# The last block's MLP joined to the low-rank down product by a precomputed 49x768 matrix, with its layer norm folded into fc1

### What is the reference?

```python
e = gelu(ln(x, r_ln) @ r_in_w.T + r_in_b)                 # router, 512 wide
g = mean(e[:, 1:, :], axis=1, keepdims=True)
f = concat([e, broadcast(g, e.shape)], axis=-1)
h1 = gelu(f @ r_o1_w.T + r_o1_b)
h2 = gelu(h1 @ r_o2_w.T + r_o2_b)
bits, indices = hard decisions of (h2 @ r_o3_w.T + r_o3_b)
xa = ln(x, ln1)
o = attention(xa; 12 heads of 64) @ wo.T + bo
h = x + bits[:, :, 0:1] * o
ff = gelu(ln(h, ln2) @ fc1_w.T + fc1_b) @ fc2_w.T + fc2_b   # 48 wide
out = h + bits[:, :, 1:2] * ff
down = einsum('bnd,krd->bknr', out, lra_down)              # 3 ranks of 256
up = einsum('bknr,kdr->bknd', down, lra_up)
out = out + einsum('bknd,bnk->bnd', up, onehot(indices, 3))
```

### Which lines change?

The down product is begun from h itself. Since out = h + bit * ff, the product of fc2 (with its bias, 49 rows) and the down weights is computed once as `join` (49x768), its first half after the last graph layer's second product, its second half after the layer norm's transposes. At the end h is turned and multiplied by the down weights; fc1 stands inside that product, after four chunks, on the same turned h; the MLP's result, scaled by the node's bit, enters the same accumulation through `join`, and enters the output through fc2 as before. The norm of h is folded: the gain is multiplied into fc1 ahead of time (in the quantised block), two short rows of sums are made from gain and bias, and mean and root of the variance are applied to fc1's result.

The 16 one-column products with the router's mean, and the bias made of them, give way to 16 products whose right operand is the mean's column repeated 128 times. Fillers: 12 and 11 are taken out of the last block, and 7 become 1 in the first feed-forward block. GpSimd's sum of residual and bias waits for the normalised rows. Tests on the type of the head number are dropped, which changes no instruction.

```diff
--- before.py
+++ after.py
@@ -250,6 +250,11 @@
 
         again, twice = cell("again"), cell("twice")
 
+        fc1w = unit(U_RO1, "fc1", "p (c n) -> p c n", c=C)
+        fold_row = tk[0:1].rearrange("p a b -> p (a b)")[:, 0:2 * MLP]
+        fold_rows, mlp = att[:, 0, 0:2 * MLP], att[:, 1, 0:MLP + 1]
+        fc2T, join = h1[:, 0:C * (MLP + 1)], row1[0:MLP + 1, :]
+
         def col(name, i=None, n=1):
             lo, hi = COLS[name]
             return cols[:, lo:hi] if i is None else cols[:, lo + i:lo + i + n]
@@ -405,6 +410,7 @@
             def residual_bias(k, bias):
 
                 pool.wait_ge(s("residual"), k)
+                pool.wait_ge(s("xn_ready"), 2 * k + 2 if k < 6 else 2 * k)
                 pool.tensor_tensor(xb[:], x[:], bias, ALU.add).then_inc(s("xb_ready"), 1)
 
             def load_row(dst, name, n=D):
...
@@ -612,6 +615,12 @@
             copy(g3[:, 0:HID2], bank(2, HID2)).then_inc(s("l2_copied"), 1)
 
             nc.scalar.activation(cell("scrap"), mhalf[:], ACT.Exp)
+            act.wait_ge(s("mlp_ps"), 1)
+            copy(fold_row, bank(7, 2 * MLP, 0, 1)).then_inc(s("mlp_copied"), 1)
+            for c in range(C):
+                nc.scalar.activation(fc1w[:, c, :], fc1w[:, c, :], ACT.Copy, scale=col("ln2_g", c))
+            act.wait_ge(s("mlp_ps"), 2)
+            copy(fold_rows, bank(7, 2 * MLP, 2 * P)).then_inc(s("mlp_copied"), 1)
             act.wait_ge(s("bits_ps"), 1)
             copy(bitsT[:, 0:D // 2], bank(4, D // 4).bitcast(BF16)).then_inc(s("bitsT_ready"), 1)
             act.wait_ge(s("gated"), 1)
@@ -620,22 +629,32 @@
 
             part_T(7)
             part_T(8)
-
+            act.wait_ge(s("mlp_ps"), 3)
+            copy(fc2T, bank(7, C * (MLP + 1))).then_inc(s("mlp_copied"), 1)
+
+            def join_out(n):
+
+                lo, hi = HALVES[n]
+                act.wait_ge(s("mlp_ps"), 4 + n)
+                copy(join[:, lo:hi], ps[0:MLP + 1, 2 * WIN + lo:2 * WIN + hi]).then_inc(s("mlp_copied"), 1)
+
+            act.wait_ge(s("xb_ready"), 4)
+            join_out(0)
 
 
             nc.scalar.activation(cell("scrap"), mhalf[:], ACT.Gelu)
 
             affine_T("zhatT_ps", xT[:].rearrange("p c n -> p (c n)"), "r_ln", "xrT_ready")
             affine_T("zhatT_ps", g1, "ln1", "xaT_ready")
+            join_out(1)
             for f in range(4):
                 act.wait_ge(s("rin_ps"), f + 1)
                 nc.scalar.activation(h1[:, f * P:(f + 1) * P], bank(f % 2, P), ACT.Gelu, bias=col("r_in_b", f)) \
                     .then_inc(s("eT_ready"), 1)
-            act.wait_ge(s("ro1_bias"), 1)
             for f in range(4):
                 act.wait_ge(s("ro1_ps"), f + 1)
                 nc.scalar.activation(h1[:, 512 + f * P:512 + (f + 1) * P], bank(6 + f % 2, P), ACT.Gelu,
-                                     bias=cell("ro1_bias", 4)[:, f:f + 1]).then_inc(s("h1T_ready"), 1)
+                                     bias=col("r_o1_b", f)).then_inc(s("h1T_ready"), 1)
             for f in range(2):
                 act.wait_ge(s("ro2_ps"), f + 1)
                 nc.scalar.activation(h1[:, 1024 + f * P:1024 + (f + 1) * P], bank(f % 2, P), ACT.Gelu,
@@ -655,11 +674,15 @@
             for n, (lo, hi) in enumerate(((0, 4), (4, C))):
                 act.wait_ge(s("oT_ps"), n + 1)
                 copy(xT[0:AD, lo:hi, :], o_ps[0:AD, lo:hi, 0, :]).then_inc(s("o_even_ready"), 1)
-            affine_T("hhatT_ps", g2, "ln2", "xfT_ready")
-            act.wait_ge(s("fc1_ps"), 1)
-            nc.scalar.activation(zT[0:MLP, :], bank(3, P, 0, MLP), ACT.Gelu, bias=bias1[0:MLP, 1:2]) \
-                .then_inc(s("fc1_ready"), 1)
-            part_T(9)
+            nc.scalar.activation(cell("scrap"), mhalf[:], ACT.Gelu)
+            for n in (0, 2):
+                act.wait_ge(s("T_ps"), 25 + n)
+                copy(xT[:, 2 * n:2 * n + 2, :], bank((6, 7, 4)[n], 2 * P).rearrange("p (c n) -> p c n", n=P)) \
+                    .then_inc(s("T_outer_ready"), 1)
+            act.wait_ge(s("mlp_rows"), 1)
+            nc.scalar.activation(mlp[:, 0:MLP], mlp[:, 0:MLP], ACT.Gelu).then_inc(s("mlp_copied"), 1)
+            act.wait_ge(s("mlp_ps"), 7)
+            copy(zT[0:MLP + 1, :], bank(5, P, 2 * P, MLP + 1)).then_inc(s("mlp_copied"), 1)
             part_T(10)
 
 
...
@@ -1214,8 +1234,6 @@
             nc.vector.tensor_scalar(gmean, gmean, 1.0 / (P - 1), None, ALU.mult).then_inc(s("gmean_ready"), 1)
             dve.wait_ge(s("q_ps"), 1)
             biased_T(g2[:], 2 * WIN, col("bq")).then_inc(s("q_ready"), 1)
-            dve.wait_ge(s("ro1g_ps"), 1)
-            nc.vector.tensor_tensor(cell("ro1_bias", 4), bank(6, 4), col("r_o1_b"), ALU.add).then_inc(s("ro1_bias"), 1)
             dve.wait_ge(s("k_ps"), 1)
             biased_T(g3[:], 4 * WIN, col("bk")).then_inc(s("k_ready"), 1)
 
@@ -1257,17 +1275,31 @@
                 nc.vector.tensor_copy(xT[AD:P, lo:hi, :], o_ps[AD:P, lo:hi, 1, :]).then_inc(s("o_odd_ready"), 1)
             for n, (lo, hi) in enumerate(HALVES):
                 dve.wait_ge(s("wo_ps"), n + 1)
-                link(nc.vector.scalar_tensor_tensor(out=g1[:, lo:hi], in0=ps[:, 4 * WIN + lo:4 * WIN + hi],
-                                                    scalar=bit[:, 0:1], in1=g3[:, lo:hi], op0=ALU.mult, op1=ALU.add))
+                nc.vector.scalar_tensor_tensor(out=g1[:, lo:hi], in0=ps[:, 4 * WIN + lo:4 * WIN + hi],
+                                               scalar=bit[:, 0:1], in1=g3[:, lo:hi], op0=ALU.mult, op1=ALU.add) \
+                    .then_inc(s("h_res"), 1)
+                dve.wait_ge(s("h_res"), n + 1)
                 statistics(n, g1)
-            normalise(12, g4, g1, "hhat_ready")
-            affine_T("hhatT_ps", g2, "ln2", "xfT_ready")
-
-            for n, (lo, hi) in enumerate(HALVES):
-                dve.wait_ge(s("fc2_ps"), n + 1)
-                nc.vector.scalar_tensor_tensor(out=g3[:, lo:hi], in0=ps[:, lo:hi], scalar=bit[:, 1:2], in1=g1[:, lo:hi],
-                                               op0=ALU.mult, op1=ALU.add).then_inc(s("out_rows"), 1)
-            part_T(9)
+            link(nc.vector.bn_aggr(mv[:], stats[:].rearrange("p a b -> p (a b)")))
+            nc.vector.tensor_scalar(var[:], mv[:, 1:2], LN_EPS, None, ALU.add).then_inc(s("var_ready"), 1)
+            dve.wait_ge(s("T_ps"), 26)
+            nc.vector.tensor_copy(xT[:, 2:4, :], bank(7, 2 * P).rearrange("p (c n) -> p c n", n=P)) \
+                .then_inc(s("T_inner_ready"), 1)
+
+            shift = cell("mean_share")
+            dve.wait_ge(s("rstd_ready"), 12)
+            link(nc.vector.tensor_scalar(shift, mv[:, 0:1], rstd[:], -1.0, ALU.mult, ALU.mult))
+            dve.wait_ge(s("mlp_copied"), 2)
+            link(nc.vector.scalar_tensor_tensor(out=fold_rows[:, MLP:2 * MLP], in0=fold_rows[:, 0:MLP], scalar=shift,
+                                                in1=fold_rows[:, MLP:2 * MLP], op0=ALU.mult, op1=ALU.add))
+            dve.wait_ge(s("mlp_ps"), 6)
+            nc.vector.scalar_tensor_tensor(out=mlp[:, 0:MLP], in0=bank(5, MLP), scalar=rstd[:],
+                                           in1=fold_rows[:, MLP:2 * MLP], op0=ALU.mult, op1=ALU.add) \
+                .then_inc(s("mlp_rows"), 1)
+            link(nc.vector.tensor_copy(mlp[:, MLP:MLP + 1], bit[:, 1:2]))
+            dve.wait_ge(s("mlp_copied"), 6)
+            nc.vector.tensor_scalar(mlp[:, 0:MLP], mlp[:, 0:MLP], bit[:, 1:2], None, ALU.mult).then_inc(s("mlp_rows"), 1)
+            link(nc.vector.tensor_tensor(xb[:], x[:], g1[:], ALU.add))
 
             for k in range(3):
                 if k != 1:
@@ -1276,10 +1308,13 @@
                                                sel[:, k:k + 1], None, ALU.mult)
                 last.then_inc(s("rank_rows"), 1)
             part_T(10)
-            dve.wait_ge(S["xb_ready"], 5)
+            for n, (lo, hi) in enumerate(HALVES):
+                dve.wait_ge(s("mlp_ps"), 8 + n)
+                link(nc.vector.tensor_tensor(xb[:, lo:hi], ps[:, lo:hi], xb[:, lo:hi], ALU.add))
             for n, (lo, hi) in enumerate(HALVES):
                 dve.wait_ge(s("final_ps"), n + 1)
-                nc.vector.tensor_tensor(xb[:, lo:hi], ps[:, lo:hi], xb[:, lo:hi], ALU.add).then_inc(s("result_ready"), 1)
+                nc.vector.tensor_tensor(xb[:, lo:hi], ps[:, 2 * WIN + lo:2 * WIN + hi], xb[:, lo:hi], ALU.add) \
+                    .then_inc(s("result_ready"), 1)
 
 
 
@@ -1336,11 +1371,21 @@
                 if c == 2:
                     pe.wait_ge(s("T_inner_ready"), k)
 
-            def product(k, u, name, at, signal, biased=False):
+            def turn_fc2():
+
+                pe.wait_ge(s("in_fc2"), 16)
+                for c in range(C):
+                    last_ = tr(bank(7, MLP + 1, c * (MLP + 1)), row0[0:MLP + 1, c * P:(c + 1) * P],
+                               ident[0:MLP + 1, 0:MLP + 1])
+                last_.then_inc(s("mlp_ps"), 1)
+
+            def product(k, u, name, at, signal, biased=False, between=None):
 
```

(96 more changed lines are left out.)

### Where does the old version spend its time?

One profiled execution on the slowest core, in us unless ns is written; L12 is line 12 of the kernel. 1 busy time (PEld: TensorE's weight loads), 2 busy tenths in 40 slices (PEclk: granted clock), 3 DMA queues, 4 the chain that ended last, 5 costly groups with the idle time before them and its releaser, 6 DMA issues.

```text
span 391.8 us, 4106 instructions
## 1 busy us (share of the span) xinstructions
PE 358.7 (92%) x1564; PEld 231.0 (59%) x1564; DVE 185.1 (47%) x541; ACT 59.7 (15%) x132; POOL 43.9 (11%) x71
## 2 busy tenths in 40 slices
PE   7999999899999999889799998952997999999797
PEld 3666565657666565444465564621464999966454
DVE  4934636575484853685448435156514110172421
ACT  2012110111011110120022110110020201161310
POOL 5900000200000020400400003020202000000010
PEclk9999999999999999999899999885799696999999
DMA  8999999898826250899999968541047200000001
GB/s 297 414 413 429 422 419 423 331 357 303 315 81 243 72 251 5 348 414 403 415 387 418 422 243 324 223 164 79 15 151 273 100 2 0 2 1 2 0 0 40
DMA packets 10454, 90.10 MB, mean 230 GB/s; under 512 B 2147, under 2 KB 2787, under 8 KB 6339
## 3 DMA queue, kind: packets, MB, share of 16 engines
q1 hardware_dynamic: 8238, 84.91, 54.3%
q0 software_dynamic: 800, 3.54, 2.5%
q10 hardware_dynamic: 1396, 1.40, 1.1%
HBM read 89.45 MB, written 0.39 MB: 229 GB/s over the span
## 4 chain that ended last, share of the span: by engine, by line
PE 74%; issue 12%; DVE 10%; POOL 2%; ACT 1%; DVEq 0%; POOLq 0%
PE ps L1403 14%; PE ps L1369 13%; PE ps L1347 10%; PE ps L1685 8%; PE ps L1295 4%; PE ps L1391 3%; PE ps L1762 2%; PE ps L1432 2%; PE ps L1734 2%; PE ps L1470 2%; PE ps L1315 2%; POOL rstd L367 1%; DVE ring L833 1%; DVE xn L691 1%; PE ps L1703 1%
## 5 line engine op out<-in xcount | busy, mean ns | idle before, releaser
L1369 PE MATMUL ps<-ring,xT 128*128 128x512 f32 (+1 forms) x168 | 56.4, 486 | 0.0
L1403 PE MATMUL ps<-ring,h 128*128 128x512 f32 (+1 forms) x168 | 55.6, 486 | 0.0
L1403 PEld LDWEIGHTS ps<-ring,h 128*128 128x128 f32 x168 | 31.2, 190 | 21.9 <-issue 20.1
L1369 PEld LDWEIGHTS ps<-ring,xT 128*128 128x128 f32 x168 | 30.8, 191 | 19.5 <-issue 17.7
L1347 PE MATMUL ps<-ring,xT 128*128 128x512 f32 (+1 forms) x120 | 40.2, 492 | 0.1
L1347 PEld LDWEIGHTS ps<-ring,xT 128*128 128x128 f32 x120 | 22.8, 194 | 16.3 <-issue 15.0
L1295 PE MATMUL ps<-shiftm 128*128 128x512 bf16 x103 | 28.6, 432 | 2.1 <-POOL shiftm L385 2.1
L367 POOL TENSOR_TENSOR rstd<-var,mhalf 128x1 f32<-128x1 f32 x10 | 6.5, 646 | 186.2 <-DVE var L684 150.4
L742 DVE CUSTOM_DVE_ANT_0 g<-h,avec 128x768 f32<-128x768 f32 x9 | 8.6, 958 | 36.3 <-ACT h L491 24.8
L833 DVE TENSOR_SCALAR ring<-ring,idxb,ewb 128x128 bf16<-128x128 bf16 x99 | 22.5, 306 | 0.0
L491 ACT ACTIVATE xT<-ps 128x256 f32<-128x256 f32 (+2 forms) x22 | 8.7, 393 | 82.7 <-PE ps L1306 41.2
(11 more groups left out here) (333 smaller groups left out, 475.2 us busy)
## 6 DMA issues: line engine op xcount, KB each, us to landing
ring<-in_gat_w SPq DMA_DIRECT2D x15, 2304.0 KB, 11.2
avec<-in_gat_a SPq DMA_DIRECT2D x9, 768.0 KB, 8.5
ring<-in_l_w SPq DMA_DIRECT2D x3, 2304.0 KB, 34.0
ring<-in_gat_w SPq DMA_DIRECT2D x6, 384.0 KB, 5.8
ring<-in_l_w SPq DMA_DIRECT2D x2, 1152.0 KB, 6.5
ring<-in_l1f_w1a SPq DMA_DIRECT2D x1, 2304.0 KB, 21.4
ring<-in_l1f_w1b SPq DMA_DIRECT2D x1, 2304.0 KB, 26.0
ring<-in_l1f_w2a SPq DMA_DIRECT2D x1, 2304.0 KB, 32.0
```

The lines of the kernel that those rows point to most:

```text
L1369: last = mm(ps[:, at + lo:at + hi], xT[:, c, :], w[:, c, lo:hi], start=(c == 0), stop=(c == C - 1))
L1403: last = mm(ps[:, 4 * WIN + lo:4 * WIN + hi], h2[:, par * D + c * P:par * D + (c + 1) * P], w[:, c, lo:hi], start=False, stop=False)
```

### What were the times without the change?

| what | time or share |
|---|---|
| median of three runs | 398.16 us |
| profiled execution | 393.6 us |
| its span | 391.8 us |
| TensorE (PE) busy | 358.7 us, 92% |
| VectorE busy | 185.1 us, 47% |
| ScalarE busy | 59.7 us, 15% |
| TensorE on the chain that ended last | 74% of the span |
| end of the last graph layer's second product | 297.74 us |
| transposes of the last block's normalised rows | 302.31 to 303.04 us |
| end of the one-column products of r_o1 | 324.40 us |
| issue of the load of the down weights | 288.68 us |
| issue of the load of r_o1 and fc1 | 221.40 us |

### What was expected?

The prediction took TensorE to bound the whole last block. Its terms, 4.4 + 3.2 + 0.5 - 0.4, summed to 7.7 us gained, for a forecast of 390.5 us, range 386.5 to 395.

### Faster or slower?

Faster: a run takes 4.3% less time than it did.

The changed kernel took 380.0 us, the median of four runs (379.25 to 381.0), against 397.01 us of the kernel before beside it (395.05 to 398.86). The ratio is 0.9574 with a 95% interval of 0.9515 to 0.9632. The forecast of 390.5 us had the direction right and the size wrong: 17 us were gained, and its range ended at 386.5 us. The profiled execution took 379.25 us, its span is 377.5 us, 14.3 us less than the span before.

A forecast was written before the change was run, and what follows sets the result against it.

The forecast's parts named there:

- The end of the last block: Between the attention's output product and up: down starts 8.5 us earlier, some work returns to TensorE, up gains 4.4 us.
- The joined product and the turning of fc2: Ahead of r_in: the 49x768 product's last 2.7 us and turning fc2 delay r_in by about 3 us.
- The reason given: At r_in and wq: with TensorE kept busy in the norm, the half-clock stretch should vanish and return 2.6 us.
- The 16 one-column products given up: At the router's mean: sixteen full products save 0.5 us and should keep the clock, 2.7 us more.
- Six fillers less in the first feed-forward block: In the first block: six fewer filler matmuls may give 0.5 us.
- Folding the norm: The folding of the norm falls into an idle stretch and costs nothing.

The follow-up runs named there:

- the three small parts undone: Changed kernel with GpSimd's wait taken out, the router's one-column products put back and seven fillers in the first block again: median 392.96 us.
- the three small parts without it: Kernel before plus GpSimd's wait, the router's mean as full products and one filler in place of seven; no joined product, no fold: 383.96 us.
- one variant here: Changed kernel without GpSimd's wait for the normalised rows before its sum of residual and bias: 384.57 us.

### Why was the prediction wrong?

**The main cause of the gain was left out.** The sum had no term for the line by which GpSimd's sum of residual and bias waits for the normalised rows. That line alone, added to the kernel before, took it from 398.74 to 383.46 us, a ratio of 0.9633 (0.9566 to 0.9701), where the whole change has 0.9574 (0.9515 to 0.9632). Against the three shortest of the seven runs of the kernel before, 392.34 to 395.63 us, it is still 11.5 us. The prediction read only the last block and one set of fillers; the line acts in norms of earlier blocks, which the chain of waits showed with a normalisation of 1.97 us at 188.12 us and one of 1.96 us at 242.25 us, where others of the same shape took 0.48 us.

**The direct part of it is 3 us.** GpSimd began its sum, 1.79 us long, 0.06 us ahead of VectorE's normalisation, and VectorE stood until that operation was over: the two halves took 2.44 us instead of 0.87. In the trace before, two of three such norms are on the path, 1.5 us each; behind the third TensorE was still in its fillers. When the sum read another tile and took 0.33 us less, the normalisation became shorter by the same 0.33 us, so it is the running operation that holds VectorE up and not the tile x that both read. The Trainium skill, "SBUF — State Buffer", section "Who interferes with whom", says that VectorE and GpSimd share a pair of ports, that when VectorE runs in a mode which uses it whichever of the two issues first has the pair for its whole instruction while the other "fully blocks", and that a `tensor_scalar`, which the normalisation is, can enter such a mode. The trace agrees, with its 0.06 us of lead and its 1.6 us of delay; the mode itself no run here shows.

**The rest is TensorE's clock.** In the profile before, TensorE came back from the two held norms at its lower level, 1.2 GHz: six transposes and a short product behind the second stall took 1.10 and 2.70 us, without it 0.94 and 1.49, and the granted clock was 0.50 from 246 to 248 us. It need not: with the joined product left in and the three small parts undone, the same two stalls were followed by a clock of 1.00 and 0.99. Over the whole program every run of the kernel before for which the clock was recorded had a mean granted clock of 0.936 to 0.956, with times from 392.34 us (0.956) to 400.25 us (0.936); with the wait alone it was 0.973 to 0.977 in each of four runs, and so it was with the whole change. In the profiles the wait alone gains 10.9 us of span, 3.0 of them directly; of the other 7.9, 3.0 lie in the matmuls behind the two held norms and 4.1 at the router's products, far behind the last sum, all of them stretches at half clock that are gone or shorter. How a stall before 245 us brings a low clock at 304 us is not shown by any run: the idle stretch ahead of r_in was 6.5 us with the wait and without it, and the clock behind it was full in one profile and half in the other. That link stays open.

**The gains do not add up.** Without the wait the finished kernel took 384.57 us, only 4.6 more than with it, although the wait alone gives 11 to 15 us to the kernel before. Behind the first feed-forward block the profiles give the wait 11.3 us in the kernel before and 4.2 in the finished one. Of the 7.1 us that differ, 2.7 lie in r_in and wq, 1.4 in the router's and k products behind them and 1.7 behind the first held norm: places where the finished kernel kept full clock without the wait. In all five profiles that have the joined product, r_in and wq ran at full clock, which gives 13.6 us and not the 16.34 of before. What one part has already won back there, another cannot win again.

**The terms of the prediction held where they could be read.**

- The end of the last block, where norm and MLP no longer stand ahead of the down product, 4.4 us forecast: 4.5 us at the start of the up product, 4.25 at the end of the span.
- The joined product and the turning of fc2, 3 us of delay ahead of r_in, the router's first product, forecast: 6.84 us were gained ahead of it and 3.84 were left, so 3.0. In return r_in and wq took 13.6 instead of 16.34 us, 2.7 us against 2.6 forecast. The reason given, an idle TensorE in the norm, is only half right, since with the wait alone they took 13.63 us behind the same idle stretch.
- The 16 one-column products given up, 3.2 us forecast with the clock behind them: put back into the changed kernel they made the chain from r_in to wv 3.5 us longer, and the median went from 380.0 to 382.61 us. In all four profiles that have them the 120 passes behind them ran partly at half clock, 15.29 to 16.40 us.
- Six fillers less in the first feed-forward block, 0.5 us forecast: 0.92 us between the two profiles, both at full clock there.
- Folding the norm, no cost forecast: none can be seen in the chain of waits, where the quantised block starts and ends 6.84 us earlier.

So the failed step is the missing term, GpSimd's wait put at nothing: 5.9 us of the 14.3 us between the two profiles. The terms that were there measured 4.25 + 3.5 + 0.9 - 0.3 = 8.4 us, against the 7.7 us forecast. The remaining difference to 17 us lies in the kernel before: its profiled execution took 393.6 us at a mean clock of 0.952 and its median is 397.01, and other runs of it had clocks down to 0.936.

**What the joined product itself is worth** is small. With the three small parts undone and it alone left, the kernel took 389.9 to 395.9 us beside 396.65 us of the kernel before, too spread for a verdict; by the chain it gains 4.25 us at the end and gives back 3.0 us ahead of r_in. What else the runs show of it is the full clock at r_in. That it keeps the clock steady is not shown: the three small parts without it ran from 380.04 to 387.26 us and the whole change from 379.25 to 381.0, but it alone spread over 6 us, at mean clocks of 0.944 and 0.965. More than half of what its profile lost against the changed kernel lies in the first feed-forward block, at a granted clock of 0.52 where both the kernel before and the changed kernel had 1.00; why is open.

### What carries over to other kernels?

Price every line of a change, also the one that only adds a wait: look in the chain of waits for an operation whose duration is several times that of its twins, and at what another engine runs in the same microseconds. Work on GpSimd that nobody needs yet is best started when VectorE's operation on the critical path is over. Where the clock is lost in several places, a part's worth depends on which others are there, so take a part out of the finished kernel and also put it alone into the old one. Compare two profiles place by place before you credit a difference to an edit: one variant here had lost 2.4 us before its edited line first acted.

### What was not expected of the hardware?

- A sum of 1.79 us on GpSimd that started 0.06 us ahead held a VectorE operation of 0.48 us up to 1.96 us.
- Products with a right operand of one column keep TensorE busy by the profile, 3.5 to 3.9 us for 32 passes, and yet the granted clock behind them fell to 0.50; with the column repeated 128 times, work of about the same length, it stayed at 1.00.
- One program's time moved with the granted clock from run to run on one core: 380.04 us at 0.982 and 387.26 us at 0.956.
